# VectorE takes one maximum ahead of the last subtraction, at the end of contexts of odd number

## The chip, the cores and the metric

The kernel runs on one core of a Trainium2 chip. Its time is the device time of one execution in microseconds (us); lower is better. A core has five engines that run their own instruction streams and wait for one another by semaphores: TensorE (PE in the rows; PEld is its weight load), VectorE (DVE), ScalarE (ACT), GpSimd (POOL) and SyncE (SP), which here issues nearly all DMAs.

## The reference

A gated cross-attention block and a mixture of experts, each added to a residual stream. There are 16 contexts of 1500 keys, and 56 queries for each; 16 heads share each context.

```python
# x (16, 56, 128), context (16, 1500, 128), 16 heads of 64
xn = _ln(x, ln1_s, ln1_b);  cn = _ln(context, lnc_s, lnc_b)
q = xn @ Wq;  k, v = jnp.split(cn @ Wkv, 2, axis=-1)
k = jnp.concatenate((nk, k), axis=2);  v = jnp.concatenate((nv, v), axis=2)   # one null key and value
sim = jnp.einsum('bhid,bhjd->bhij', q * scale, k)
attn = jax.nn.softmax(jnp.where(mfull, sim, max_neg), axis=-1)
out = einsum('bhij,bhjd->bhid', attn, v)  ...  @ Wo
x = x + jnp.tanh(g_xattn[0]) * _ln(out, lno_s, lno_b)
# then, with h = layernorm(x): router scores, argmax over 8 experts, GELU feed-forward of the chosen one
x = x + jnp.tanh(g_ffn[0]) * ffn(h)
```

## The kernel before

The keys and values are never formed: the weights are folded into the queries, so that the scores are a product of the normalised context with 896 folded queries (16 heads x 56), and the output is a product of the probabilities with that same context. Floats are split into two fp16 halves (`zTh`/`zTl`, `qh`/`ql`, `PP` with its high and low part), and three products stand for one.

A context `b` is worked through in `NC` = 12 chunks of 125 keys. For a chunk:
- TensorE makes the scores in PSUM: `sim`, six matmuls of line 1238, into one of two pairs of banks of `S`;
- ScalarE takes the exponential in place (line 676) and then copies it rounded to fp16 to `PP` (line 681);
- VectorE subtracts that copy from the exponential, which gives the low half: `sub`, line 967. It signals `lo_done`;
- TensorE adds the chunk to the accumulator `A` in six matmuls of line 1259 (`pv`).

The chunks overlap: in step `c` of context `b`, TensorE makes the scores of chunk `c + 2`. In steps 10 and 11 these are chunks 0 and 1 of context `b + 1` (`ahead`). The scores of a chunk wait for `lo_done` of the chunk two before it, as they overwrite its banks.

For a stable softmax a bound of each query's largest score is wanted before its context starts. In steps 0 to 6 of context `b`, TensorE makes coarse scores of context `b + 1` for this, 21 matmuls of line 1298 (`aux`), three a step, which alternate between the two banks of `X`; VectorE takes the maximum of each: `reduce`, line 1033. Matmul `j` signals `mx_ready`, maximum `j` signals `mx_red`, and matmul `j` waits for maximum `j - 2`, which read its bank. Matmul 0 waits also for the transposed context (`zTh`, first half), and matmul 14 for its second half. GpSimd centres, scales and splits a context (`z_hi`, `z_lo`), in a stream with other work, and SyncE's queue has it transposed by DMA (line 369).

The order of work is written out by hand, on each engine by a `body(b, p, f)` for one context, with `p` = `b % 2`. Around the end of a context VectorE does: in step 11 half of the copy of the accumulator (`a_half`, line 1018, which waits for the context's last `pv`), then `sub` for chunk 1 of the next context; in step 0 of the next context three maxima (0 to 2), then `sub` for chunk 2. TensorE does in that time the scores of chunk 2, matmul 0 of line 1298, three matmuls of `pv`, matmul 1, three of `pv`, matmul 2, and then the scores of chunk 3. Behind contexts of even number from 2 on, TensorE makes in addition the output projection of two contexts ahead of that (`project`), in a bank of `X`, which VectorE reads in `take_y`.

`iterate` and VectorE's own lines run contexts -1, 0 and 1 as straight code, pairs of an even and an odd context in a hardware loop, and the last ones as straight code again. VectorE's loop takes contexts 2 to 11. The loop's branch thus stands behind an odd context.

Of the kernel before, what the change touches and what calls it, by code (L numbers as in the profile page):

```python
# [5 lines left out]
def gated_cross_attention_moe_kernel(nc, x, ctx, mask, cols, rows, Wq, Wkv, Wo, wr, w1, b1, w2, b2,  # L6
# [28 lines left out]
    DH = INNER // H  # L35
    NP = H // 2
    E, _, F = w1.shape
    FC = F // 128
    NC = 12
# [6 lines left out]
    NMX = 3 * RT  # L46
# [22 lines left out]
    with es:  # L69
# [226 lines left out]
        def ahead(b, c):  # L296

            return (b, c + 2) if c + 2 < NC else (b + 1, c + 2 - NC)
# [528 lines left out]
        def _(dve):  # L827
            ch = Chain(dve_step, dve.wait_ge)

            def stats(dst, src, n, done):  # L830
                for c in range(n):
                    ins = dve.bn_stats(dst[:, c, :], src[:, c, :])
                ins.then_inc(done, 1)
# [40 lines left out]
            def halves():  # L874

                dve.wait_ge(xt_copied, 3)
                ch.link(dve.tensor_copy(xTh[:, 0:GTOK], xT[:, 0:GTOK]))
                dve.tensor_tensor(xTl[:, 0:GTOK], xT[:, 0:GTOK], xTh[:, 0:GTOK], ALU.subtract).then_inc(xhl_done, 1)
# [42 lines left out]
            def residual(step):  # L921

                ts = slice(0, GT)
                y = y_s[:, ts, :]
                if step == 0:
                    dve.wait_ge(x8_small, 2)
                    ch.link(dve.tensor_tensor(y, y, wide8(mu8[:, 0:GT], GT), ALU.subtract))
                if step == 1:
                    ch.link(dve.tensor_tensor(y, y, wide8(rs8[:, 0:GT], GT), ALU.mult))
                if step == 2:  # L930
                    ch.link(dve.tensor_tensor(y, y, lno_s.unsqueeze(1).broadcast_to([TT, GT, D]), ALU.mult))
                if step == 3:
                    ch.link(dve.tensor_tensor(y, y, lno_b.unsqueeze(1).broadcast_to([TT, GT, D]), ALU.add))
                if step == 4:
                    dve.wait_ge(tanh_done, 1)
                    ch.link(dve.scalar_tensor_tensor(x_s[:, ts, :], y, gates[:, 0:1], x_s[:, ts, :], ALU.mult, ALU.add))
                if step == 5:
                    stats(st8, x_s[:, ts, :], GT, x8_stats)

            def tokens():  # L940

                ts = slice(0, GT)
                dve.wait_ge(x8_small, 3)
                ch.link(dve.tensor_tensor(xn[:, ts, :], x_s[:, ts, :], wide8(mu8[:, 0:GT], GT), ALU.subtract))
                dve.tensor_tensor(xn[:, ts, :], xn[:, ts, :], wide8(rs8[:, 0:GT], GT), ALU.mult).then_inc(xt_in, 1)
# [17 lines left out]
            def sub(b, c):  # L963

                k = c % PB
                dve.wait_ge(hi_done, NC * b + c + 1)
                dve.tensor_tensor(Pl[:, k, :].rearrange("p (a r) -> p a r", a=2),  # L967
                                  S[0:CK, 2 * (c % 2):2 * (c % 2) + 2, 0:HR],
                                  Ph[:, k, :].rearrange("p (a r) -> p a r", a=2), ALU.subtract).then_inc(lo_done, 1)

            def reciprocals(b):

                dve.wait_ge(tot_done, b + 1)
                dve.reciprocal(R7[:, :], tot7[:, :]).then_inc(r_done, 1)

            def take_y(b, bank):

                dve.wait_ge(y_ready, b)
                dst = y_s[:, :, :].rearrange("p t d -> p (t d)")
                lo_ = (b - 2) * (D // 2)  # L980
                v = dst[:, lo_:lo_ + D] if isinstance(b, int) else dst[:, bass.ds(lo_, D)]
                dve.scalar_tensor_tensor(v, X[0:TT, bank, 0:D], 1.0 / W_SCALE, NVb[:, :], ALU.mult,
                                         ALU.add).then_inc(y_done, 2)

            def queries(n, p, j, banks=X, early=False):

                if early:
                    dve.wait_ge(null_done, 2 * n + j + 1)
                else:
                    dve.wait_ge(qhi_done, n + 3)  # L990
                low_half(n, p, j, banks)

            def low_half(n, p, j, banks):

                dve.scalar_tensor_tensor(ql[:, p, j * HR:(j + 1) * HR], banks[:, j, 0:HR], rowmask[:, 0:1],
                                         qh[:, p, j * HR:(j + 1) * HR], ALU.mult,
                                         ALU.subtract).then_inc(qlo_done, 1)

            def query_hi(n, p):

                dve.wait_ge(q_ready, 2 * n + 2)
                dve.wait_ge(sim_done, NC * (n - 1))
                ch.link(dve.tensor_scalar(qh[:, p, HR:R], X[:, 1, 0:HR], rowmask[:, 0:1], rowbias[:, 0:1], ALU.mult,
                                          ALU.add))
# [8 lines left out]
            def a_half(b, b_ge1):  # L1013

                dve.wait_ge(pv_done, NC * b + NC)
                if b_ge1:
                    dve.wait_ge(an_done, b)
                dve.tensor_copy(Af[:, HR:R], A[:, 1, 0:HR]).then_inc(a2_copied, 1)

            def context_stats(n, p, ks, ld_value):  # L1020

                if ks[0] == 0:
                    dve.wait_ge(zc_done, n)
                    dve.wait_ge(ld_ctx[p], ld_value)
                for k in ks:
                    ins = dve.bn_stats(st[:, k, :], raw[:, p, k, :])
                if ks[-1] == NC - 1:
                    ins.then_inc(stats_done, 1)

            def reduce(nb, np_, j):  # L1030

                dve.wait_ge(mx_ready, NMX * nb + j + 1)
                dve.reduce_max(mx4[:, np_].rearrange("q k t -> q (k t)")[:, j:j + 1], X[:, j % 2, 0:KB],  # L1033
                               AX).then_inc(mx_red, 1)

            def body(b, p, f):
                nb, np_ = b + 1, 1 - p
                for c in range(NC):
                    if f["prep"]:
                        for j in range(3 * c, min(3 * c + 3, NMX)):  # L1040
                            reduce(nb, np_, j)
                    if c == 6 and f["prep"]:
                        dve.wait_ge(mx_red, NMX * (nb + 1))
                        dve.wait_ge(null_in, 16 * (nb + 1))
                        if f["prev"]:
                            dve.wait_ge(t7_done, nb)
                        dve.tensor_reduce(mneg[:, :], mx4[:, np_].rearrange("q k t -> q t k"), AX, ALU.max,
                                          negate=True).then_inc(mneg_done, 1)
                    if c == NC - 1 and f["main"] and f["prep"]:
                        a_half(b, f["tail"])  # L1050
                    if c == 9 and f["znext"] and f["main"]:
                        query_hi(b + 2, p)
                        low_half(b + 2, p, 1, X)
                    if c == 10 and f["znext"] and f["main"]:
                        queries(b + 2, p, 0)
                    if c == 11 and not f["main"]:
                        queries(b + 2, p, 1, early=True)
                    if c in STATS and f["load"]:
                        context_stats(b + 3, 1 - p, STATS[c], 16 * ((b - p) // 2 + 2 + p) if isinstance(b, int)
                                      else (b - p) * 8 + 32 + 16 * p)  # L1060
                    if (f["main"] and c + 2 < NC) or (f["prep"] and c + 2 >= NC):
                        sub(*ahead(b, c))
                    if c == 10 and not f["main"]:
                        queries(b + 2, p, 0, early=True)
                    if f["group"]:
                        if c == 0:
                            dve.wait_ge(y_done, NT)
                            stats(st8, y_s[:, 0:GT, :], GT, x8_stats)
                        if 2 <= c <= 4:
                            residual(2 * (c - 2))  # L1070
                            residual(2 * (c - 2) + 1)
                        if c == 7:
                            tokens()
                        if c == 9:
                            halves()
                        if c == 11:
                            route(0)
                    if c == 4 and f["tail"]:
                        reciprocals(b - 1)
                    if c == NC - 1 and f["y"]:  # L1080
                        take_y(b, 0)
# [408 lines left out]
```

## Time and profile before

| | us |
|---|---|
| median of 3 runs | 722.81 |
| lowest, highest | 722.08, 723.14 |
| the profiled execution | 722.68 |
| its span, first to last instruction | 720.9 |

Busy in the span: TensorE 681.9 us, VectorE 589.1, ScalarE 493.8, GpSimd 387.7. 1.8 us of the profiled execution lie outside the span. The contexts take from about 60 to 620 us; before them the weights are folded, behind them the experts follow. Times in the rows are counted from the span's start. An instruction's row gives its start and its duration, and in brackets the idle time of its engine ahead of it, with what ended it.

### The profile page before, as it was taken

What the parts mean: (1) busy time and instruction counts of PE and PEld (TensorE: products, weight loads), DVE (VectorE), ACT (ScalarE), POOL (GpSimd) and SP (SyncE); (2) the same over time, 40 slices, a digit from 0 to 9 for tenths busy, and PEclk for the clock granted to TensorE, in tenths of its full rate; (3) what the DMA queues carried; (4) which work ended last, traced back from release to release, by engine and by line L of the source; (5) the groups of instructions that cost most, each with busy time, mean ns of one, the idle gap of its engine ahead of it and who ended that gap; (6) DMA issues with size and microseconds to landing.
All of it is one profiled execution on the core that took longest, in us unless ns stands there. A gap on an engine that the chain in (4) does not pass through costs nothing.

```text
span 720.9 us, 14913 instructions
## 1 busy us (share of the span) xinstructions
PE 681.9 (95%) x5041; PEld 404.0 (56%) x5041; DVE 589.1 (82%) x1030; ACT 493.8 (68%) x622; POOL 387.7 (54%) x462
## 2 busy tenths in 40 slices
PE   2698999999999999999999999999999999799997
PEld 2545555546555554565456545654565455387886
DVE  3975979787979798979897988888887866868776
ACT  1406677766776777676767677667767777778885
POOL 5668195866464746564656465646464153837100
PEclk9758999999999999999999999999999999999999
DMA  5824081447161616160606060606121201010000
GB/s 157 188 72 43 16 115 58 100 73 78 38 71 43 87 26 84 28 87 26 87 26 87 26 87 26 87 26 87 26 44 26 44 30 56 27 27 2 15 2 15
DMA packets 73993, 40.33 MB, mean 56 GB/s; under 512 B 61310, under 2 KB 68502, under 8 KB 73958
## 3 DMA queue, kind: packets, MB, share of 16 engines
q1 hardware_dynamic: 73525, 39.77, 33.0%
q8 instruction: 21, 0.34, 0.2%
q10 hardware_dynamic: 432, 0.10, 0.1%
q14 instruction: 15, 0.11, 0.1%
HBM read 26.65 MB, written 0.52 MB: 38 GB/s over the span
## 4 chain that ended last, share of the span: by engine, by line
PE 74%; DVE 8%; ACT 6%; POOL 4%; DMA 4%; issue 3%; SPq 0%; DVEq 0%; ACTq 0%; POOLq 0%
PE S L1238 24%; PE A L1259 23%; PE X L1298 10%; PE S L1395 4%; PE A L1412 3%; ACT S L676 2%; ACT PP L681 2%; DVE PP L967 2%; DMA zTh<-z_hi 2%; DMA raw<-ctx_dram 2%; PE X L1412 2%; PE A L1181 1%; PE X L1308 1%; PE X L1325 1%; PE X L1326 1%
## 5 line engine op out<-in xcount | busy, mean ns | idle before, releaser
L676 ACT ACTIVATE S<-S,mb 125x896 f32<-125x896 f32 x192 | 187.6, 977 | 156.1 <-PE S L1238 153.9
L967 DVE TENSOR_TENSOR PP<-S,PP 125x896 f16<-125x896 f32 x192 | 208.2, 1085 | 62.4 <-ACT PP L681 62.2
L1033 DVE TENSOR_REDUCE mx<-X 128x1 f32<-128x500 f32 x336 | 215.7, 671 | 18.0 <-PE X L1298 11.4
L1259 PE MATMUL A<-PP,z_hi 125*128 125x448 f16 x768 | 208.2, 352 | 0.0
L681 ACT ACTIVATE PP<-S 125x896 f16<-125x896 f32 x192 | 175.7, 915 | 5.6
L1298 PE MATMUL X<-zTh,qh 128*128 128x500 f16 x336 | 130.3, 394 | 10.0 <-DVE mx L1033 6.0
L1259 PE MATMUL A<-PP,z_lo 125*128 125x448 f16 x384 | 123.7, 352 | 0.0
L1259 PEld LDWEIGHTS A<-PP,z_hi 125*128 125x128 f16 x768 | 75.0, 98 | 69.9
L477 POOL TENSOR_TENSOR An<-Af,Rb 128x896 f32<-128x896 f32 x16 | 33.3, 2080 | 134.5 <-DMA Rb<-r_scratch 134.5
L1238 PE MATMUL S<-qh,zTh 128*128 128x448 f16 x384 | 104.1, 352 | 1.0 <-DVE PP L967 1.0
L1238 PE MATMUL S<-qh,zTl 128*128 128x448 f16 x384 | 104.0, 352 | 0.0
L1238 PE MATMUL S<-ql,zTh 128*128 128x448 f16 x384 | 103.9, 352 | 0.0
L1298 PEld LDWEIGHTS X<-zTh,qh 128*128 128x128 f16 x336 | 44.1, 132 | 48.7 <-DVE mx L1033 13.8
L1238 PEld LDWEIGHTS S<-qh,zTl 128*128 128x128 f16 x384 | 37.5, 98 | 35.1
L1238 PEld LDWEIGHTS S<-ql,zTh 128*128 128x128 f16 x384 | 37.2, 97 | 35.5
L1259 PEld LDWEIGHTS A<-PP,z_lo 125*128 125x128 f16 x384 | 37.1, 97 | 32.5
L473 POOL TENSOR_TENSOR z_lo<-zf,z_hi 125x508 f16<-125x508 f32 (+1 forms) x31 | 50.1, 1616 | 5.0 <-POOL z_hi L467 4.4
L1238 PEld LDWEIGHTS S<-qh,zTh 128*128 128x128 f16 x384 | 35.0, 97 | 31.6 <-DVE PP L967 8.8
L793 ACT ACTIVATE S<-S,b1T 128x448 f32<-128x448 f32 x64 | 38.9, 607 | 9.9 <-PE S L1395 8.0
L458 POOL TENSOR_TENSOR zf<-zf,rs 125x1536 f32<-125x1536 f32 x15 | 41.3, 2752 | 2.4 <-POOL zf L453 2.1
L453 POOL TENSOR_TENSOR zf<-raw,mu 125x1536 f32<-125x1536 f32 x15 | 41.3, 2752 | 0.2
L798 ACT ACTIVATE early<-S 128x448 f16<-128x448 f32 x64 | 34.8, 543 | 3.2
(205 smaller groups left out, 1136.3 us busy)
## 6 DMA issues: line engine op xcount, KB each, us to landing
raw<-ctx_dram SPq DMA_DIRECT2D x16, 750.0 KB
Rb<-r_scratch SPq DMA_DIRECT2D x16, 448.0 KB, 3.5
wst<-in_w_dram SPq DMA_DIRECT2D x16, 256.0 KB, 3.3
early<-in_Wkv_dram SPq DMA_DIRECT2D x2, 512.0 KB, 14.3
early<-in_Wq_dram SPq DMA_DIRECT2D x1, 512.0 KB, 5.4
Wo_s<-in_Wo_dram SPq DMA_DIRECT2D x1, 512.0 KB, 11.7
zTh<-z_hi SPq DMA_TRANSPOSE x32, 4.0
zTl<-z_lo SPq DMA_TRANSPOSE x32, 3.6
```

The lines of the kernel that those rows point to most:

```text
L453: ins = pool.tensor_tensor(zf[:, :, :], raw[:, p], wide(mu[:, :]), ALU.subtract)
L458: ch.link(pool.tensor_tensor(zf[:, :, :], zf[:, :, :], wide(rs[:, :]), ALU.mult))
L473: pool.tensor_tensor(lo, z, hi, ALU.subtract).then_inc(done, 1)
L676: act.activation(s, s, ACT.Exp, bias=mb[:, p, c:c + 1]).then_inc(e_done, 1)
L681: act.activation(Ph[:, c % PB, :].rearrange("p (a r) -> p a r", a=2), scores_of(c), ACT.Copy).then_inc(hi_done, 1)
L793: act.activation(s, s, ACT.Gelu, scale=1.0 / W_SCALE, bias=b1T[:, FC * (n % E) + f:FC * (n % E) + f + 1]).then_inc(gf_done, 1)
L967: dve.tensor_tensor(Pl[:, k, :].rearrange("p (a r) -> p a r", a=2), S[0:CK, 2 * (c % 2):2 * (c % 2) + 2, 0:HR], Ph[:, k, :].rearrange("p ( ...
L1033: dve.reduce_max(mx4[:, np_].rearrange("q k t -> q (k t)")[:, j:j + 1], X[:, j % 2, 0:KB], AX).then_inc(mx_red, 1)
L1238: ins = mm(S[:, 2 * (c % 2) + a, 0:HR], z[:, p, c, :], q[:, p, a * HR:(a + 1) * HR], start=(n == 0), stop=(n == 2))
L1259: ins = mm(A[:, a, 0:HR], z[:, p, c, :], q[:, k, a * HR:(a + 1) * HR], start=(c == 0 and n < 2), stop=(c == NC - 1 and n >= 4))
L1298: mm(X[:, j % 2, 0:KB].rearrange("p (c k) -> p c k", k=CK), qh[:, np_, t:R:RT], zTh[:, np_, blk * KC:(blk + 1) * KC, 0:CK], start=True, st ...
L1412: ins = mm(YB[k % 3], gg[:, f, t * TT:(t + 1) * TT], w[:, e, 1, f * D:(f + 1) * D], start=(i == 0), stop=(i == 3 * FC - 1))
```

## The change

In contexts with `p` = 1 that have two contexts behind them (1, 3, ..., 13), VectorE takes maximum 0 of the next context's step 0 already in step 11, between the copy of the accumulator and the last `sub`. The next context's step 0 then begins with maximum 1. What the maximum reads, writes, waits for and signals is the same. The other engines' code is not touched.

```diff
+            def first(c, p, f):
+
+                return 1 if c == 0 and p == 0 and f["b_ge2"] else 0
+
             def body(b, p, f):
                 nb, np_ = b + 1, 1 - p
                 for c in range(NC):
                     if f["prep"]:
-                        for j in range(3 * c, min(3 * c + 3, NMX)):
+                        for j in range(3 * c + first(c, p, f), min(3 * c + 3, NMX)):
                             reduce(nb, np_, j)
...
                     if c == NC - 1 and f["main"] and f["prep"]:
                         a_half(b, f["tail"])
+                    if c == NC - 1 and p == 1 and f["main"] and f["znext"]:
+                        reduce(nb + 1, p, 0)
```

VectorE at the end of the loop's odd context (3, 5, 7, 9 and 11), before. `COPY Af<-A` is the half copy, `TENSOR_TENSOR PP<-S,PP` is `sub`, `TENSOR_REDUCE mx<-X` is a maximum. The rows behind the branch are the straight code that follows the loop; within the loop the same maxima stand at its top:

```order
262 L1018 COPY Af<-A 128x448 [waits an_done,pv_done]
263 L966 REGISTER_ALU
264 L967 TENSOR_TENSOR PP<-S,PP 125x896 [waits hi_done]
265 L1088 REGISTER_ALU
266 L1088 COMPARE_AND_BRANCH
267 L1033 TENSOR_REDUCE mx<-X 128x1 [waits mx_ready] x3
268 L967 TENSOR_TENSOR PP<-S,PP 125x896 [waits hi_done]
```

The same place with the change:

```order
261 L1018 COPY Af<-A 128x448 [waits an_done,pv_done]
262 L1032 REGISTER_ALU
263 L1033 TENSOR_REDUCE mx<-X 128x1 [waits mx_ready]
264 L966 REGISTER_ALU
265 L967 TENSOR_TENSOR PP<-S,PP 125x896 [waits hi_done]
266 L1094 REGISTER_ALU
267 L1094 COMPARE_AND_BRANCH
268 L1033 TENSOR_REDUCE mx<-X 128x1 [waits mx_ready] x2
269 L967 TENSOR_TENSOR PP<-S,PP 125x896 [waits hi_done]
```

One maximum, with the register instruction that makes the value it waits for, has moved from behind the branch to ahead of the subtraction; two are left behind it.

TensorE at the same place, which is the same before and after: the last `pv` of the odd context, the branch, the scores of chunk 2 and maximum matmul 0 with what it waits for.

```order
1022 L1259 MATMUL A<-PP,z_hi 128x448
1023 L324 REGISTER_ALU
1024 L324 COMPARE_AND_BRANCH
1025 L1238 MATMUL S<-qh,zTh 128x448 [waits lo_done]
1026 L1238 MATMUL S<-qh,zTh 128x448
1027 L1238 MATMUL S<-ql,zTh 128x448 x2
1028 L1238 MATMUL S<-qh,zTl 128x448 x2
1029 L1298 MATMUL X<-zTh,qh 128x500 [waits null_done,qlo_done,zth_in_first_odd]
1030 L1259 MATMUL A<-PP,z_hi 128x448 [waits hi_done,a2_copied,a_copied]
```

Nothing moved here; the maximum that VectorE takes first reads what row 1029 writes.

## Rows read from the trace of the kernel before

**Rows 1.** Page, busy time, share of the span and instructions of each engine
```profile
PE 681.9 (95%) x5041; PEld 404.0 (56%) x5041; DVE 589.1 (82%) x1030; ACT 493.8 (68%) x622; POOL 387.7 (54%) x462
```
**Rows 2.** Waits of TensorE's matmuls, 99 to 600 us: total, times, longest
```profile
PE X L1298 <- DVE mx L1033: 4.4, 7, 0.7
PE X L1298 <- DMA zTh<-z_hi: 2.2, 2, 1.5
```
**Rows 3.** Timeline of VectorE, boundary behind context 9: start, duration
```profile
417.78 1.09 DVE L967 TENSOR_TENSOR PP<-S,PP 125x896 f16<-125x896 f32 x1 [0.75 <-ACT PP L681]
419.07 0.62 DVE L1018 COPY Af<-A 128x448 f32<-128x448 f32 x1 [0.19 <-PE A L1259]
420.77 1.09 DVE L967 TENSOR_TENSOR PP<-S,PP 125x896 f16<-125x896 f32 x1 [1.08 <-ACT PP L681]
421.78 1.86 DVE L1033 TENSOR_REDUCE mx<-X 128x1 f32<-128x500 f32 x3
423.56 1.08 DVE L967 TENSOR_TENSOR PP<-S,PP 125x896 f16<-125x896 f32 x1
424.56 0.67 DVE L1033 TENSOR_REDUCE mx<-X 128x1 f32<-128x500 f32 x1
425.88 0.68 DVE L1033 TENSOR_REDUCE mx<-X 128x1 f32<-128x500 f32 x1
426.47 1.08 DVE L967 TENSOR_TENSOR PP<-S,PP 125x896 f16<-125x896 f32 x1
```
**Rows 4.** Timeline of TensorE, the same stretch
```profile
418.93 0.55 PE L1238 MATMUL S<-qh,zTh 128*128 128x448 f16 x2
...
420.07 0.38 PE L1298 MATMUL X<-zTh,qh 128*128 128x500 f16 x1
...
422.50 0.42 PE L1298 MATMUL X<-zTh,qh 128*128 128x500 f16 x1 [0.70 <-DVE mx L1033]
422.76 0.54 PE L1238 MATMUL S<-qh,zTh 128*128 128x448 f16 x2
...
423.90 0.38 PE L1298 MATMUL X<-zTh,qh 128*128 128x500 f16 x1
...
425.46 0.38 PE L1298 MATMUL X<-zTh,qh 128*128 128x500 f16 x1
```
**Rows 5.** Timeline of ScalarE, the rounded copy of chunk 2
```profile
421.62 0.92 ACT L681 ACTIVATE PP<-S 125x896 f16<-125x896 f32 x1
```
**Rows 6.** Timeline, copy and first maximum matmul behind contexts 3, 5, 7
```profile
206.43 0.62 DVE L1018 COPY Af<-A 128x448 f32<-128x448 f32 x1 [0.20 <-PE A L1259]
208.32 0.40 PE L1298 MATMUL X<-zTh,qh 128*128 128x500 f16 x1 [0.72 <-DMA zTh<-z_hi]
210.12 0.54 PE L1238 MATMUL S<-qh,zTh 128*128 128x448 f16 x2
...
277.31 0.62 DVE L1018 COPY Af<-A 128x448 f32<-128x448 f32 x1 [0.19 <-PE A L1259]
278.61 0.40 PE L1298 MATMUL X<-zTh,qh 128*128 128x500 f16 x1
...
348.19 0.62 DVE L1018 COPY Af<-A 128x448 f32<-128x448 f32 x1 [0.19 <-PE A L1259]
349.32 0.40 PE L1298 MATMUL X<-zTh,qh 128*128 128x500 f16 x1
```
**Rows 7.** DMAs issued ahead of the boundaries behind contexts 3 and 9: us to landing
```profile
zTh<-z_hi SPq DMA_TRANSPOSE x1, 4.1
...
zTh<-z_hi SPq DMA_TRANSPOSE x1, 3.2
```
**Rows 8.** Timeline of GpSimd and TensorE in context 2
```profile
137.25 2.13 POOL L503 TENSOR_TENSOR wl<-wst,wh 128x1024 f16<-128x1024 f32 x1
...
150.68 0.39 PE L1298 MATMUL X<-zTh,qh 128*128 128x500 f16 x1 [1.50 <-DMA zTh<-z_hi]
```

## Prediction

> **What bounds the kernel now.** I read the busy shares first: TensorE has a matmul in flight for 95% of the span, VectorE is busy for 82% [rows 1]. Next the waits of TensorE between 99 and 600 us, where the sixteen contexts are worked through: a matmul stood still behind a VectorE maximum seven times, 4.4 us in all, and behind a transposing DMA twice, 2.2 us [rows 2]. In this stretch TensorE otherwise runs without a gap, so a time saved counts only if it closes one of these stops. Then I read the boundary between context 9 and context 10, engine by engine. I count its times from the start of VectorE's copy of the accumulator, 419.07, and write +x for x us behind it.
>
> Before, VectorE [rows 3]: copy until +0.62; idle; last subtraction (chunk 1 of context 10) from +1.70 to +2.79, when ScalarE's rounded copy is there; three maxima from +2.71 to +4.57; subtraction of chunk 2 from +4.49. TensorE [rows 4]: the first maximum matmul starts at +1.00, the third at +3.43, since it writes the bank that the first maximum must have read. That maximum ended at 421.78 + 0.67 = 422.45, and the matmul started 0.05 later at 422.50. The scores of chunk 3 follow at +3.69. So a maximum whose data are long there waits behind a subtraction whose data come later, and TensorE waits for both. These stops are what the change is aimed at.
>
> **The change part by part.** It adds and removes no instruction that an engine computes with, no wait and no DMA. At seven boundaries (behind contexts 1, 3, 5, 7, 9, 11, 13) one maximum goes ahead of one subtraction on VectorE. Queued behind the moved wait are now this subtraction and, through it, TensorE's scores of chunk 3. No DMA queue is passed.
>
> How long the first maximum must wait: from the start of a maximum's matmul to VectorE's start on it I take 425.88 - 425.46 = 0.42 [rows 3, 4]. So:
> - first maximum: +1.00 + 0.42 = +1.42, until +2.09;
> - subtraction: 0.08 ahead of that end, as at 423.56 against 421.78 + 1.86 = 423.64 [rows 3]: +2.01 to +3.10, where it ended at +2.79;
> - scores of chunk 3: a subtraction that ended at 417.78 + 1.09 = 418.87 let the scores start at 418.93, 0.06 later [rows 3, 4]: +3.16. The third maximum matmul is no longer late: it can follow the first at +1.00 + 1.56 = +2.56 (425.46 - 423.90 [rows 4]), and is through before the scores.
>
> The scores stood at +3.69, so TensorE gains 0.53. What is late next is the subtraction itself: of the stop of 0.70 (by the modelled ends) a part stays.
>
> One step later: second and third maximum from +3.02 (1.01 behind the subtraction's start) to +4.28, subtraction of chunk 2 from +4.20, fourth maximum from +5.20 to +5.87, and the matmul that waits for it can start 0.05 later, +5.92. TensorE comes there at +3.16 + 1.14 + 1.56 = +5.86. So 0.06 is given back: **0.47 a boundary**, if the first maximum's data are on time. ScalarE's copy of chunk 2 ends at 421.62 + 0.92 = +3.47 [rows 5], before +4.20, and doesn't bind. In the steps behind, VectorE needs 1.00 + 1.86 less an overlap of 0.08 = 2.78 of each 2.91 (426.47 - 423.56), so it has 0.13 to spare in each. The loop's branch stands behind the subtraction as before, under its 1.09 us.
>
> If the first maximum's matmul starts by d later than +1.00, everything above moves by d, while in the kernel before it is hidden up to about 0.9, under the wait for ScalarE and the subtraction. So a boundary is worth **0.47 - d**. What sets d is the transposed context: TensorE's first maximum matmul waits for the DMA transpose. The boundaries one by one, from the copy's and the matmul's starts [rows 6]:
> - contexts 9, 11 and 13: matmul at +1.00 to +1.01, d = 0 (context 9's rows stand for the three): 3 x 0.47 = 1.41
> - context 7: 349.32 - 348.19 = 1.13, d = 0.13: 0.34
> - context 5: 278.61 - 277.31 = 1.30, d = 0.30: 0.17
> - context 3: 208.32 - 206.43 = 1.89, d = 0.89: the subtraction would end later than now, -0.42. Before, this lateness cost nothing: the scores still came at 210.12, +3.69 [rows 6]. The transpose landed 4.1 us behind its issue here, against 3.2 behind context 9 [rows 7] and up to 3.4 at the others.
> - context 1: d = 0 too, but 13 us later TensorE stops for 1.50 us until a transpose lands [rows 8]. That transpose waits for the split on GpSimd, which stands behind the expert split of 137.25 to 139.38 [rows 8], and this began before the boundary could shift it. The 0.47 turns into a longer stop: 0.
>
> Sum: 1.41 + 0.34 + 0.17 - 0.42 + 0 = **1.50 us**. Against the profiled execution: 722.68 - 1.50 = 721.18. The median of the runs shown is 722.81, 0.13 above the profiled one, so the same saving counts from there as 721.3; I keep 721.2. What a measurement can tell from no change is about 0.2%, 1.4 us.
>
> The unknown costs have both ends in rows. The start of the maximum behind its matmul is seen with VectorE already free. The first step could cost nothing where I took 0.06, which gives 0.53 a boundary, or it could cost more, which is the next rival. The delays d were seen in one execution only: context 3 could be on time (+0.89) and 5 and 7 as well (+0.43), or two more boundaries as late as context 3 (-1.8).
>
> **The rivals.**
> *VectorE sets the pace behind the boundary.* For it: VectorE has one maximum or another in hand nearly all the time, and its spare 0.13 in a step is small. If the steps can't be shortened, TensorE keeps only what VectorE keeps. Its subtraction of chunk 2 moves from +4.49 to +4.20, so a boundary is worth 0.29 - d: 3 x 0.29 + 0.16 - 0.01 - 0.60 = 0.42, that is 722.3. Against it: TensorE has waited nowhere for VectorE inside a context: the seven stops of [rows 2] are those at the boundaries behind contexts 0, 1, 5, 7, 9, 11 and 13. And the spare time is there in every step. A rule of the Trainium skill points the same way (Perfetto Trace Analysis, Identifying the Most-Contended Engine): it judges TensorE by its weight loads and the other engines by their busy share, and wants the engine with the highest such share relieved first. By 82% against 56% of weight loads [rows 1] that is VectorE, whose work here stays what it was, and then the time would stay at 722.7. The trace speaks against the rule here, as TensorE has no gap inside a context.
>
> *Context 3 is on time.* The late transpose was chance, not a part of the program. Then the boundary gives +0.47 instead of -0.42: 722.68 - 2.39 = 720.3. For it: no other landing of a first half behind an odd context took over 3.4. Against it: nothing before that boundary changes, so what delayed it can recur.
>
> *Slower: the transpose gates the subtraction.* Now VectorE's queue stands still until the transpose has landed, where before it worked on. From d = 0.47 on a boundary loses. If all six were as late as context 3, that is 6 x 0.42 = 2.5 lost: 725.2. Six delays together must pass 2.8 for any loss and 4.3 for a loss of 0.2%; in this trace they are 1.32. So it needs the transposes some 0.5 us later on average than here, and the chain that leads to them (reciprocals in the context before, two DMAs, GpSimd) runs as before.
>
> *It doesn't do what it says:* excluded as a case of its own, since the order of the instructions shows the swap at each of these boundaries.
>
> **How the numbers follow.** Forecast as summed, 721.2: 0.50, of which about 0.30 lies beyond 0.2% below the median and 0.20 within. Context 3 on time, 720.3: 0.18, all faster. VectorE's pace, 722.3: 0.20, all within 0.2%. Transposes late: 0.12, of it 0.09 slower by over 0.2% and 0.03 within. Together: faster 0.48, same 0.43, slower 0.09. The range runs from 719.9 (contexts 3 and 5 or 7 on time) to 723.1 (VectorE's pace, and one or two more late transposes); only the case of late transposes and the far ends of the others stay out.
>
> **What would show it right or wrong.** In the profile of the changed kernel, at the boundary behind context 9: the maximum about 1.42 behind the copy's start, the subtraction at about 2.01, the scores of chunk 3 at about 3.16 instead of 3.69. Behind context 3 the scores should come later than +3.69 if its transpose is late again. The stop on the transpose in context 2 should grow from 1.50 to about 2. Between a boundary and the next copy the distances should be those of before. It would be wrong if the maximum starts much later than 0.42 behind its matmul, if TensorE shows new stops behind VectorE's maxima inside even contexts, or if the first maximum matmul stands behind +1.5 at most boundaries.

## The result, and the profile after

The changed kernel is faster by 0.33%: 719.66 us as the median of 10 runs (719.15 to 722.12), the kernel before 722.55 in the same measurement (720.81 to 723.32). The ratio is 0.9967, with a 95% interval of 0.9956 to 0.9978, so by the ratio the change saves 2.4 us (0.0033 x 722.8), between 1.6 and 3.2. The two medians lie 2.9 apart; below, the ratio with its interval is used.

| | before | after |
|---|---|---|
| median, us | 722.55 | 719.66 |
| the profiled execution | 722.68 | 720.57 |
| its span | 720.9 | 718.8 |
| VectorE's busy time | 589.1 | 587.6 |

Nothing was taken off any engine. The page of the changed kernel, busy times (answers to [rows 1]):

```profile
PE 684.2 (95%) x5041; PEld 404.2 (56%) x5041; DVE 587.6 (82%) x1030; ACT 493.6 (69%) x622; POOL 387.7 (54%) x462
```

TensorE's waits between 99 and 600 us, total, times, longest (answers to [rows 2]):

```profile
PE X L1304 <- DMA zTh<-z_hi: 2.0, 1, 2.0
PE S L1244 <- DVE PP L967: 1.4, 7, 0.2
PE X L1304 <- DVE mx L1033: 0.7, 1, 0.7
PE X L1304 <- ACT PP L681: 0.5, 1, 0.5
```

Of seven stops of 0.7 us behind a maximum one is left. It is the one at the boundary behind context 0, which the change doesn't touch. In the place of the others stand stops of 0.2 behind the subtraction. The 1.50 us on the transpose in context 2 has become 2.0.

The boundary behind context 9, VectorE (start, duration; answers to [rows 3]):

```profile
417.14 0.62 DVE L1018 COPY Af<-A 128x448 f32<-128x448 f32 x1 [0.20 <-PE A L1265]
418.56 0.68 DVE L1033 TENSOR_REDUCE mx<-X 128x1 f32<-128x500 f32 x1 [0.80 <-PE X L1304]
419.16 1.08 DVE L967 TENSOR_TENSOR PP<-S,PP 125x896 f16<-125x896 f32 x1
420.16 1.25 DVE L1033 TENSOR_REDUCE mx<-X 128x1 f32<-128x500 f32 x2
421.33 1.08 DVE L967 TENSOR_TENSOR PP<-S,PP 125x896 f16<-125x896 f32 x1
422.33 1.86 DVE L1033 TENSOR_REDUCE mx<-X 128x1 f32<-128x500 f32 x3
424.11 1.08 DVE L967 TENSOR_TENSOR PP<-S,PP 125x896 f16<-125x896 f32 x1
```

TensorE in the same stretch (answers to [rows 4]):

```profile
418.15 0.38 PE L1304 MATMUL X<-zTh,qh 128*128 128x500 f16 x1
418.94 0.38 PE L1304 MATMUL X<-zTh,qh 128*128 128x500 f16 x1
419.72 0.38 PE L1304 MATMUL X<-zTh,qh 128*128 128x500 f16 x1
420.30 0.55 PE L1244 MATMUL S<-qh,zTh 128*128 128x448 f16 x2 [0.20 <-DVE PP L967]
...
421.44 0.38 PE L1304 MATMUL X<-zTh,qh 128*128 128x500 f16 x1
...
423.05 0.42 PE L1304 MATMUL X<-zTh,qh 128*128 128x500 f16 x1
423.31 0.54 PE L1244 MATMUL S<-qh,zTh 128*128 128x448 f16 x2
```

Counted from the copy, 417.14: the first maximum at +1.42, the subtraction at +2.02, the scores of chunk 3 at 420.30, which is +3.16 and was +3.69. VectorE no longer stands idle for 1.08 us behind its copy, but for 0.80. The third maximum matmul, which stood still for 0.70 us, now follows the second by 0.78 without a wait.

**What a boundary is worth** is read from the distance between two half copies. From one odd context's copy to the next even one's it was 34.58 to 34.59 us in the kernel before; the copy behind context 10 stands there at 453.66, 34.59 behind the 419.07 of [rows 3]. After:

```profile
417.14 0.62 DVE L1018 COPY Af<-A 128x448 f32<-128x448 f32 x1 [0.20 <-PE A L1265]
...
451.29 0.62 DVE L1018 COPY Af<-A 128x448 f32<-128x448 f32 x1 [0.20 <-PE A L1265]
```

This is 34.15, and 34.14 or 34.15 at the boundaries behind contexts 5, 7, 9 and 11: **0.43 to 0.44 a boundary**. Behind context 3 it is 34.21, with the first maximum matmul at +1.05. Over odd contexts from 3 on the distance is 36.29 or 36.30 in both kernels. Behind context 13 the first matmul came late:

```profile
558.02 0.62 DVE L1018 COPY Af<-A 128x448 f32<-128x448 f32 x1 [0.19 <-PE A L1265]
559.73 0.42 PE L1304 MATMUL X<-zTh,qh 128*128 128x500 f16 x1 [0.54 <-ACT PP L681]
560.19 0.68 DVE L1033 TENSOR_REDUCE mx<-X 128x1 f32<-128x500 f32 x1 [1.54 <-PE X L1304]
560.78 1.08 DVE L967 TENSOR_TENSOR PP<-S,PP 125x896 f16<-125x896 f32 x1
561.92 0.36 PE L1244 MATMUL S<-qh,zTh 128*128 128x448 f16 x1 [0.20 <-DVE PP L967]
```

The matmul stands at +1.71 (d = 0.71), the maximum at +2.17, the subtraction at +2.76, the scores at +3.90 instead of +3.69; the distance grew from 33.34 to 33.65. The profile names ScalarE as the one that ended the matmul's wait. What was late is the transpose, which landed 4.4 us behind its issue instead of 3.2 (its row stands in the last section): issued at 555.32, it landed at +1.66, 0.05 before the matmul started. In e3 and e4 below, where transposes are late by the edit, the matmul behind context 13 starts 0.05 behind the landing as well (+1.84 and +1.89, +1.92 and +1.96).

In sum, from the first to the last half copy: 594.17 - 99.29 = 494.88 before, 591.67 - 98.59 = 493.08 after, 1.80 us less. This is 0.38 over context 4, four times 0.44, 0.30 lost over context 14 and 0.04 over context 2. The start-up ahead of the first copy was 0.70 shorter, which the change can't cause, and the part behind the last was 0.40 longer; 1.80 + 0.70 - 0.40 = 2.1, the difference of the spans. The 0.40 lies in context 15. What it takes scatters from 36.7 to 37.2 us in the profiles of all kernels here: 36.8 before, 37.2 after, 36.9 when the changed kernel ran again (e1). So neither part belongs to the change, and this scatter wasn't looked into.

### The profile page after: what moved, and what is told of

The parts are those of the page before. It is cut to its first block, busy times and chain, and to the rows that moved or that the text cites. A ratio compares the mean times of both kernels' runs of the same rounds, so it can differ in the third digit from the quotient of the medians.

```text
span 718.8 us, 14913 instructions
## 1 busy us (share of the span) xinstructions
PE 684.2 (95%) x5041; PEld 404.2 (56%) x5041; DVE 587.6 (82%) x1030; ACT 493.6 (69%) x622; POOL 387.7 (54%) x462
## 4 chain that ended last, share of the span: by engine, by line
PE 75%; DVE 7%; POOL 6%; DMA 5%; ACT 3%; issue 2%; SPq 1%; DVEq 0%; ACTq 0%; POOLq 0%
PE S L1244 25%; PE A L1265 24%; PE X L1304 10%; PE S L1401 4%; PE A L1418 3%; DVE PP L967 3%; DMA early<-in_Wkv_dram 2%; PE X L1418 2%; POOL wl L503 1%; DMA zTh<-z_hi 1%; PE A L1187 1%; DMA Rb<-r_scratch 1%; PE X L1314 1%; ACT S L676 1%; PE X L1330 1%
## 5 line engine op out<-in xcount | busy, mean ns | idle before, releaser
L1244 PEld LDWEIGHTS S<-ql,zTh 128*128 128x128 f16 x384 | 37.2, 97 | 35.5
```

The lines of the kernel that those rows point to most:

```text
L1244: ins = mm(S[:, 2 * (c % 2) + a, 0:HR], z[:, p, c, :], q[:, p, a * HR:(a + 1) * HR], start=(n == 0), stop=(n == 2))
```

## The experiments

The theory: a boundary gives 0.43 - d, where d is how late the first maximum matmul starts beyond +1.00. Rivals were that VectorE's pace gives it back, that lateness of the transpose costs nothing or is hidden as before, and that the gain comes from elsewhere. e1 to e4 ran on one chip, e5 to e8 on a second and e9 to e12 on a third, each group beside runs of the kernel before; across the groups the ratios are to be compared. Times are medians; "over context n" is the distance between the half copies behind contexts n - 1 and n.

| kernel | median, us | ratio to before | 95% interval |
|---|---|---|---|
| e1, the change again | 720.58 | 0.9970 | 0.9952 to 0.9987 |
| e2, two maxima ahead | 724.71 | 1.0029 | 1.0013 to 1.0045 |
| e3, before, transposes swapped | 724.85 | 1.0028 | 1.0009 to 1.0047 |
| e4, changed, transposes swapped | 727.62 | 1.0068 | 1.0040 to 1.0095 |
| e5, changed, and behind context 0 | 719.75 | 0.9954 | 0.9934 to 0.9975 |
| e6, before, expert split moved | 720.96 | 0.9969 | 0.9950 to 0.9987 |
| e7, changed, expert split moved | 718.23 | 0.9929 | 0.9900 to 0.9957 |
| e8, e7 and behind context 0 | 719.10 | 0.9942 | 0.9921 to 0.9963 |
| e9, before, transpose issued earlier | 721.93 | 0.9989 | 0.9974 to 1.0003 |
| e10, changed, transpose earlier | 719.83 | 0.9966 | 0.9951 to 0.9980 |
| e11, e10 and expert split moved | 718.01 | 0.9939 | 0.9916 to 0.9963 |
| e12, e11 and behind context 0 | 717.08 | 0.9928 | 0.9905 to 0.9952 |

### e1: the changed kernel once more

Edit: none.

> The changed kernel once more, on the chip and in the hour of the next three. My theory: a boundary behind an odd context gives 0.43 us - d, d being how late the first maximum matmul starts against +1.00; context 1's gain is lost in the stop on the transpose in context 2. With all six others on time that is 2.6 us (ratio to before 0.9964), and each landing of about 4 us instead of 3.2 costs 0.7 to 0.9 of it. Rival (VectorE's pace): 0.29 - d a boundary, at most 1.7 us. In the profile: subtraction at +2.0, scores of chunk 3 at +3.16 where d = 0; copy to copy over an even context 34.15 instead of 34.58.

The gain is there again, 0.30%. Its profile has 34.14 or 34.15 over contexts 4, 6, 8 and 10, 32.91 over context 14 (33.34 before), and 34.36 over context 12, where d is 0.20: 34.58 - 0.43 + 0.20 = 34.35. So lateness struck at another boundary than in the kernel before (context 3 above all) and in the first profile of the changed kernel (context 13). It isn't tied to one boundary of the program.

### e2: two maxima ahead of the subtraction

```diff
-                return 1 if c == 0 and p == 0 and f["b_ge2"] else 0
+                return 2 if c == 0 and p == 0 and f["b_ge2"] else 0
...
                         reduce(nb + 1, p, 0)
+                        reduce(nb + 1, p, 1)
```

> Two maxima instead of one go ahead of the last subtraction. My theory, by the same sum: the second maximum's data are there at +1.79 + 0.42 = +2.21, so the subtraction starts at +2.80 and ends at +3.89, the scores of chunk 3 start at +3.95 (before: +3.69, with one maximum: +3.16). So a boundary loses 0.26 against the kernel before: over six boundaries 1.6 us slower than before, 4.1 slower than the change, and context 2's stop shrinks from 1.5 to about 1.2. Rival (what helps is that VectorE has fewer maxima left behind the boundary): faster than with one maximum, or the same.

VectorE and one row of TensorE behind context 9:

```profile
420.17 0.62 DVE L1018 COPY Af<-A 128x448 f32<-128x448 f32 x1 [0.19 <-PE A L1266]
421.59 1.47 DVE L1033 TENSOR_REDUCE mx<-X 128x1 f32<-128x500 f32 x2 [0.80 <-PE X L1305]
422.97 1.08 DVE L967 TENSOR_TENSOR PP<-S,PP 125x896 f16<-125x896 f32 x1
424.11 0.55 PE L1245 MATMUL S<-qh,zTh 128*128 128x448 f16 x2 [0.99 <-DVE PP L967]
```

The second maximum pushes the subtraction to +2.80 and the scores to 424.11 - 420.17 = +3.94, later than the +3.69 of before. The distance over context 10 is 34.84, a loss of 0.26, where the changed kernel gains 0.43. In the medians e2 is 4.1 us above e1, as expected, and 2.0 above the kernel before on the same chip (722.68), where 1.6 was expected. So what a boundary is worth follows from where the subtraction ends, and not from the number of maxima that are out of the way: one ahead wins, two lose.

### e3 and e4: the first matmul made late on purpose

In odd contexts the low half's transpose is issued ahead of the high half's, which the maximum matmul waits for. e3 does this in the kernel before, e4 in the changed one.

```diff
-            def turn(p, half):
+            def turn(p, half, low_first=False):
...
-                for z, zT, landed in ((z_hi, zTh, zth_in), (z_lo, zTl, ztl_in)):
+                pair = ((z_hi, zTh, zth_in), (z_lo, zTl, ztl_in))
+                for z, zT, landed in (pair[::-1] if low_first else pair):
...
-                    turn(p, 0)
+                    turn(p, 0, f["main"] and p == 1)
```

> The kernel before, but in odd contexts the transpose of the low half is issued ahead of that of the high half, so that the high half, for which the first maximum matmul waits, lands some 1.2 us later. My theory: d becomes 0.9 to 1.7; the kernel before hides 0.87 of it, and pays the rest: 0 to 0.8 a boundary, in all about 1.9 us slower than before (724.4). Rival (the transposes don't matter at these boundaries): the same as before.

> The same swap of the two transposes in the changed kernel. My theory: the change pays the whole of d, so with d over 0.87 it is 0.34 + 0.10 = 0.44 slower a boundary than e3_before_swap: over six boundaries 2.6 us slower than that one, about 4.5 slower than before (727). Rival: the change is worth its 2.6 us here as well, as the maximum is taken ahead whatever the transposes do.

e4 is 2.8 us above e3 (2.6 expected): with late transposes the change costs about as much as it gains with early ones. e3 itself is 2.2 above the kernel before on the same chip, where 1.9 was expected. The boundary behind context 9 in e3:

```profile
420.11 0.62 DVE L1019 COPY Af<-A 128x448 f32<-128x448 f32 x1 [0.20 <-PE A L1260]
...
421.81 1.09 DVE L968 TENSOR_TENSOR PP<-S,PP 125x896 f16<-125x896 f32 x1 [1.08 <-ACT PP L682]
...
422.30 0.40 PE L1299 MATMUL X<-zTh,qh 128*128 128x500 f16 x1 [1.02 <-DMA zTh<-z_hi]
...
424.10 0.54 PE L1239 MATMUL S<-qh,zTh 128*128 128x448 f16 x2
```

and in e4:

```profile
423.76 0.62 DVE L1019 COPY Af<-A 128x448 f32<-128x448 f32 x1 [0.19 <-PE A L1266]
...
425.76 0.40 PE L1305 MATMUL X<-zTh,qh 128*128 128x500 f16 x1 [0.83 <-DMA zTh<-z_hi]
426.20 0.68 DVE L1034 TENSOR_REDUCE mx<-X 128x1 f32<-128x500 f32 x1 [1.81 <-PE X L1305]
426.79 1.08 DVE L968 TENSOR_TENSOR PP<-S,PP 125x896 f16<-125x896 f32 x1
427.93 0.55 PE L1245 MATMUL S<-qh,zTh 128*128 128x448 f16 x2 [0.20 <-DVE PP L968]
```

In e3 the matmul comes at +2.19, but the subtraction still starts at +1.70, and only TensorE's own lateness is left (scores at +3.99). In e4 the matmul comes even earlier, at +2.00, and the subtraction at +3.03, because it stands in line behind the maximum (scores at +4.17).

The profiles of the two give the price at many values of d. The first column is where the first maximum matmul started, less 1.00. Numbers without a label come from the changed kernel and e4 (middle column) and from e3 (right column):

| d | over the even context, changed order | order of before |
|---|---|---|
| 0 | 34.14, 34.15 | 34.58, 34.59 (kernel before) |
| 0.05 | 34.21 | |
| 0.13, 0.30, 0.89 | | 34.59 each (kernel before) |
| 0.20 | 34.36 (e1) | |
| 0.31 | 34.47 (e8) | |
| 0.60 | 34.75 (e7) | |
| 0.98 to 1.00 | 35.16 | 34.67, 34.69 |
| 1.05 | 35.20 | |
| 1.19 | | 34.88, 34.89 |
| 1.35 to 1.38 | 35.54 | 35.04 |

With the changed order each microsecond of lateness costs a full one from the first on: 34.15 + d, within 0.02. With the order of before the first 0.88 are free (1.19 - 0.31 and 1.35 - 0.46 both leave 0.88 to 0.89, and at 0.89 the kernel before still took its 34.59), and only then it costs. The two cross at d = 0.43. One boundary of e4 lies off this, behind context 3, where the matmul was at +3.18 and the distance 37.54; TensorE's granted clock was at its lower level there for a while (last section).

### e5: the same swap behind context 0 too

```diff
-                return 1 if c == 0 and p == 0 and f["b_ge2"] else 0
+                return 1 if c == 0 and ((p == 0 and f["b_ge2"]) or f["second"]) else 0
...
-                    if c == NC - 1 and p == 1 and f["main"] and f["znext"]:
+                    if c == NC - 1 and (p == 1 or f["zero"]) and f["main"] and f["znext"]:
                         reduce(nb + 1, p, 0)
```

(`zero` and `second` are new flags for contexts 0 and 1.)

> The change also behind context 0, where the first maximum matmul stands at +1.01 as well and TensorE stops for 0.7 us. My theory: 0.43 more, as copy to copy over context 1 34.15 instead of 34.58, and the GpSimd chain that makes context 2 stop starts earlier by the same, so it isn't lost: 3.0 us below before. Rival (everything ahead of context 2's stop is absorbed there): context 1 is shorter by 0.43 and context 2 longer by 0.43, no gain over the change.

Over context 1 the distance is 34.15, where it was 34.59: the same 0.44 at a boundary that isn't even behind an odd context, only one without the output projection. Context 2 takes 36.22 with a stop of 1.9 us, so the two contexts together take 70.37, against 70.89 in the changed kernel's profile: the 0.44 isn't lost in the stop. The theory held, and the rival did not. As a median it stands where the changed kernel does (719.75 against 719.66 and 720.58). The interval of its ratio overlaps that of the change, so 0.44 more can't be told from the medians; the profile shows it.

### e6 and e7: the stop in context 2 taken away

The experts are split by GpSimd beside the contexts. Of context 1's two experts one is moved to the contexts at the end, and one of those behind them, so that GpSimd comes to the split of context 3's data sooner. e6 does this in the kernel before, e7 in the changed one.

```diff
-        EXPERTS_SPLIT = {0: (0, 1), 1: (2, 3), B - 2: (4, 5), B - 1: (6, 7)}
-        EXPERTS_LOADED = {0: (2, 3), 1: (4, 5), B - 2: (6, 7)}
+        EXPERTS_SPLIT = {0: (0, 1), 1: (2,), B - 2: (3, 4), B - 1: (5, 6)}
+        EXPERTS_LOADED = {0: (2, 3), 1: (4,), B - 2: (5, 6), B - 1: (7,)}
...
             normalise(1)
+            split_expert(7)
```

> The kernel before, with the split of expert 3 moved out of context 1 (experts 3 and 4 are split in context 14, 5 and 6 in context 15, 7 behind the last context). It leaves no work out. GpSimd has 4.3 us less ahead of context 3's split, so its transpose lands in time and TensorE's stop in context 2 (1.5 us in the profile before, 1.98 and more with the change) goes: copy to copy over context 2 36.26 becomes 34.58, 1.7 us or more below before. Rival (the stop comes from contention among the DMAs and not from GpSimd's order): it stays, no gain.

> The changed kernel with the same move of the experts. My theory: with the stop gone the boundary behind context 1 gives its 0.43 as well: copy to copy over context 2 34.15. So it lies 7 x 0.43 = 3.0 us below e6_exp_before, and 4.7 below before. Rival (the saving behind context 1 is lost elsewhere): 34.58 there, and 2.6 below e6_exp_before.

e6 alone is worth 0.31%. The matmul that stood still in context 2, maximum matmul 14, runs through in both. The copy behind context 1 and this matmul in e6:

```profile
131.91 0.62 DVE L1019 COPY Af<-A 128x448 f32<-128x448 f32 x1 [0.20 <-PE A L1260]
...
147.05 0.38 PE L1299 MATMUL X<-zTh,qh 128*128 128x500 f16 x1
```

It stands at +15.14, where it was at +16.81 in the kernel before (150.68, copy at 133.87), and in e7 at +14.70 (147.96, copy at 133.26), 0.44 closer. The transpose that it waits for is issued at +3.8 in e6 and was issued at +8.2 before, 4.4 us earlier, while its landing takes 8.1 us and took 8.5. So the stop went by GpSimd's order, and not because the DMA got faster.

The distance over context 2 is 34.58 in e6 and 34.14 in e7. So the boundary behind context 1 does give its 0.44 once nothing waits behind it, and in the changed kernel it was swallowed by the stop, as the prediction had it. From e6 to e7 are 2.7 us (3.0 expected). In the profiles it is 2.3: five boundaries of 0.44, 0.29 behind context 13, where d is 0.12, and a loss of 0.16 behind context 11 (34.75, d = 0.60).

### e8: e7 with the swap behind context 0

Edit: that of e5 on top of e7.

> Both: the change behind contexts 0, 1, 3, ..., 13, and the experts moved. My theory: 8 x 0.43 = 3.4 below e6_exp_before, some 5.1 below before (717.4): the fastest of all. Rival: as e7_exp_after.

This missed: 719.10, no faster than e7. The profile has 34.14 over context 1 and 34.15 over context 2, as wanted, but 35.17 over context 4, 34.26 over context 10 and 34.47 over context 12. Behind context 3 the matmul stood at +2.01:

```profile
202.91 0.62 DVE L1019 COPY Af<-A 128x448 f32<-128x448 f32 x1 [0.20 <-PE A L1266]
...
204.92 0.40 PE L1305 MATMUL X<-zTh,qh 128*128 128x500 f16 x1 [0.84 <-DMA zTh<-z_hi]
```

The excess over 34.15, 1.02 + 0.11 + 0.32 and 0.07 over context 6, is 1.5 us of lateness, again by 34.15 + d; context 14 has 0.18 more (33.08 against the 32.90 of e5). Whether the swap behind context 0 itself brings such lateness, or chance did, was open. e9 to e12 are for that.

### e9 and e10: the transpose issued earlier

If lateness of the high half's transpose is what eats the gain, an earlier issue must bring it back, and must be worth nothing in the kernel before, where it is hidden. SyncE's queue waited until GpSimd had both halves split before it issued either. Now GpSimd signals the high half by itself, and SyncE issues its transpose then.

```diff
-                    wait_ge(split1_done, b + 3)
-                    turn(p, 0)
+                    for z, zT, landed, s_, v in ((z_hi, zTh, zth_in, split1h_done, b + 2),
+                                                 (z_lo, zTl, ztl_in, split1_done, b + 3)):
+                        wait_ge(s_, v)
+                        sp.dma_start_transpose(zT[:, p, 0:ZC, :],
+                                               z[:, p, 0:ZC, :].rearrange("p c d -> p (c d)")).then_inc(landed[p][0], 16)
...
-                    split(b + 2, p, 0, split1_done)
+                    split(b + 2, p, 0, split1_done, split1h_done, 1)
```

> The kernel before, with the transpose of the high half issued as soon as GpSimd has made that half (about 2.1 us earlier, a semaphore between the two halves), so that d is 0 at every boundary. My theory: the kernel before hides any d up to 0.87 under its subtraction, so this is worth nothing: scores of chunk 3 at +3.69, copy to copy 34.58, the same time as before. Rival (the early transpose frees the whole chain): faster than before.

> The changed kernel with the same early transpose. My theory: the first maximum matmul stands at +1.01 behind all seven odd contexts, also where an instruction fetch makes a landing late, so d = 0 everywhere: six times 0.43 = 2.6 below e9_early_before, and 0.2 to 0.5 below the change alone in the mean (its d summed to 0.75 and 0.20 in two profiles). Rival: d is set by something else than the transpose's issue, and stays spread.

The issue moved from about 2.5 us ahead of the copy to about 4.9. e9 can't be told from the kernel before (0.9989, interval up to 1.0003), with 34.58 or 34.59 over contexts 4 to 12 of even number, and the scores at +3.69. e10 is 2.1 us below it in the medians, where 2.6 was expected, and 2.8 between the first and the last half copy of the profiles. In its profile every first maximum matmul behind an odd context stands at +1.00 or +1.01, and contexts 4, 6, 8, 10 and 12 all take 34.14. The other half of the forecast, 0.2 to 0.5 below the change alone, can't be seen: e10's ratio is 0.9966, those of the change alone 0.9967 and 0.9970. So that the earlier issue takes the lateness away rests on the profiles. TensorE's waits in e10, 99 to 600 us:

```profile
PE X L1308 <- DMA zTh<-z_hi: 1.6, 1, 1.6
PE S L1248 <- DVE PP L971: 1.4, 7, 0.2
PE X L1308 <- DVE mx L1037: 0.7, 1, 0.7
```

What is left is what was left in the changed kernel, without the late boundary.

### e11 and e12: all of it together

e11 is e10 with the expert split of e6; e12 adds the swap behind context 0 of e5.

> Early transpose, the change, and the experts moved (so context 2's stop is gone). My theory: seven boundaries of 0.43, none late: 3.0 below the experts' move alone (720.96), 718.0 or a little less; its profile has 34.15 over every even context. Rival: as e7_exp_after, 718.2, with late boundaries left.

> The same with the change behind context 0 as well. e8_exp_ctx0 measured 719.1, above e7_exp_after's 718.2; by its profile it was late at contexts 3, 11, 9 and 13 (d summed to 1.6). My theory: that was lateness, not the step behind context 0; without it this is 0.43 below e11_early_exp: 717.6, the fastest of all. Rival (the step behind context 0 costs something later): at or above e11_early_exp.

e11: 718.01, as expected, with 34.14 or 34.15 over contexts 2 to 12 of even number. e12: 717.08 (716.88 to 718.9), the fastest kernel here, 0.72% below the one before and 2.8 us below the changed one by the ratios (0.9928 and 0.9967). All seven stops on a maximum are gone, and both on the transpose; TensorE's waits in e12, 99 to 600 us:

```profile
PE S L1249 <- DVE PP L972: 1.6, 8, 0.2
```

With early transposes the swap behind context 0 gives 34.14 over context 1 and brings no lateness behind contexts 3 to 13. This is one profile, but by it e8's excess was lateness that the earlier issue removes, and not a fixed price of the swap behind context 0. The medians of e11 and e12 differ by 0.9, their intervals overlap widely; the 0.44 of that swap rests on the profiles.

## Why the prediction was right

The forecast was faster by 1.5 us, at 721.2; it is faster by 2.4. The kind of result and the mechanism were right. The size was off in one term of the sum, the lateness, and the case that the prediction held at 0.18, context 3 on time with 2.39 us, is the one that came. That 2.39 meets the measured 2.4 so closely is luck: it took each boundary at 0.04 too much, and took off 0.43 for lateness behind contexts 5 and 7 that did not come again. The 1.5 of the forecast lies just below the measured interval of 1.6 to 3.2.

- **What bounds the kernel.** Right. TensorE's stops fell, VectorE's work stayed, and the time followed TensorE. The reading of the busy shares by which the time would stay did not come: the kernel gained 0.33% with VectorE busy at the same 82%. The Trainium skill (Perfetto Trace Analysis, Identifying the Most-Contended Engine) isn't contradicted by this, since the prediction used only half of what the page says of TensorE: it judges that engine's headroom by MFU, the matmul work done as a share of the peak, beside the weight loads. MFU was left out. A single step shows what it would say, as an estimate from the rows: in 2.91 us TensorE has twelve matmuls of 448 columns and three of 500, 6876 columns, which at one column a cycle of the granted 2.4 GHz are 2.87 us. So TensorE is full inside a context, and VectorE, with 2.78 of the 2.91 by the prediction's sum, is a little less so; the shares of 82% and 56% hide this.
- **The boundary, first step.** Right to 0.01: maximum at +1.42, subtraction at +2.02 (predicted +2.01), scores of chunk 3 at +3.16. It gained 0.53.
- **The step behind.** The subtraction of chunk 2 stands at +4.19 (predicted +4.20), the matmul behind the fourth maximum at +5.91 (+5.92). Given back are 0.09 to 0.10 rather than 0.06, as the distance between the copies fell by 0.43 to 0.44 and not by 0.47. The rows show where: 0.05 by the wait for the fourth maximum, as summed, and 0.04 right behind it. The matmul that had waited takes 0.42 instead of 0.38, and the scores follow it 0.26 later (423.05, 423.31) and not 0.22, as they do behind the same matmul before (425.46, 425.68). The third maximum matmul had the same 0.42 and 0.26 while it waited (422.50, 422.76 in [rows 4]). The sum had no term for this; over six boundaries it is 0.2 us.
- **d costs one to one in the new order, and is hidden up to 0.9 in the old.** Right, by e3 and e4: 34.15 + d against 0.88 hidden. The threshold is 0.43 instead of 0.47.
- **Which boundaries are late.** This is the step that failed: "nothing before that boundary changes, so what delayed it can recur". The sum took the lateness of one execution, 0.13, 0.30 and 0.89 behind contexts 7, 5 and 3, as that of the program. In the changed kernel's profile these were 0.01, 0.01 and 0.05, and context 13, counted at d = 0, was late by 0.71; in e1's profile it was context 11, by 0.20. In total lateness was 1.32 in the profile of before, 0.77 and 0.20 in these two. Six boundaries at 0.43 give 2.6 less the lateness, and the sum took off 1.32. What it is on average isn't known: the measured 2.4 would leave 0.2, but its interval of 1.6 to 3.2 is wider than that. The profile of one execution showed how large such a delay can be, but not where it comes or how often.
- **Context 1 gives nothing.** Right: the stop, which begins 15.3 us behind the copy and not 13 as written, grew from 1.50 to 1.98, the distance over context 2 went from 36.26 to 36.30, and with the stop gone (e6 to e7) the 0.44 appears.
- **VectorE sets the pace**, held at 0.20. It did not: no stop behind a maximum inside even contexts, and 0.43 instead of 0.29 a boundary.
- **Transposes late**, held at 0.12. Its mechanism is real: e4, where d is 1.00 to 1.38 at four of the six boundaries, is slower than e3 by 2.8 us. Its condition wasn't met.
- **The range**, 719.9 to 723.1, had its low end named as contexts 3 and 5 or 7 on time; that gives at most 2.7, and 719.9 takes all six. By the ratio the time is 720.4 on the scale of the runs shown (0.9967 x 722.81), inside; the median itself, 719.66, lies 0.24 below it. With all six on time the prediction's own terms give 2.8, so the low end had no room for the scatter of a median beneath it.

## What to carry to other kernels

In a queue that is worked in order, put the instruction whose data are there first ahead, and price it by when the other one ends, since here one maximum ahead gained 0.43 us and two lost 0.26. A wait that is moved ahead turns lateness that was hidden (0.88 us of it here) into time one to one; where such an instruction waits for a DMA, issue the DMA earlier first, which was worth nothing in the old order and left no boundary late in the three profiles of the new one (e10 to e12). Delays that one execution shows at one place belong in the range and not in the sum, unless something in the program puts them there: look at a second execution before pricing them.

## What the runs showed of the hardware

**A landing that takes 4.1 to 4.4 us instead of 3.2 to 3.4.** Of 56 transposes of the high half behind odd contexts, in the profiles of eight kernels, 53 landed within 3.2 to 3.4 us, and three took 4.1 to 4.4: behind context 3 before, behind context 13 after, and behind context 3 in e8. Just these three have a DMA that fetches instructions (queue q8) within 0.5 to 1.5 us after the issue. Landings with the earlier issue (e9 to e12) and behind the swapped transposes (e3, e4) aren't among the 56. The DMA view of 2 us behind context 13's issue after:

```profile
q8 instruction: 1, 0.02, 4.1%
issues: line engine op xcount, KB each, median us to landing
zTh<-z_hi SPq DMA_TRANSPOSE x1, 4.4
```

and of before, behind context 3:

```profile
q8 instruction: 1, 0.02, 4.2%
...
zTh<-z_hi SPq DMA_TRANSPOSE x1, 4.1
```

Fetches that came 3.5 to 4.3 us after the issue went with ordinary landings, but these had landed by then. Two that came 2.7 us after it, in e3 and e12, went with ordinary landings too (3.2 and 3.05 us). e4 has one more of the first kind: behind context 3 a fetch comes 0.8 us after the issue of the low half's transpose, which goes first there. It lands after 3.5 us instead of 3.2, and the high half's is issued 2.1 us behind it instead of 1.3, which is most of why that matmul stood at +3.18. This is a coincidence in four of four cases, and no run changed the fetches alone, so it isn't shown as the cause. The other part of the lateness came with the time of the issue, which varied from 1.9 to 2.7 us ahead of the copies behind contexts 3 to 13.

**The clock after a stop.** In e1's profile the stop of 1.92 us on the transpose in context 2 ends at 151.15. From 151.8 to 155.2 the granted clock is 0.50, the lower level of 1.2 GHz, and then 1.00 again, 2.4 GHz. Context 2 took 37.93 us instead of 36.3. Columns: stretch, length, busy time of TensorE, its weight loads, VectorE, ScalarE and GpSimd, TensorE's granted clock, DMA share, GB/s:

```profile
151.80:155.20 3.40, 3.40 (x11) 1.33 (x10) 2.24 (x4) 1.68 (x2) 2.31 (x1) 0.50 0.04 3
150.00:158.00 8.00, 6.85 (x27) 3.35 (x28) 4.97 (x8) 2.59 (x3) 3.93 (x2) 0.79 0.26 73
158.00:166.00 8.00, 8.00 (x89) 4.68 (x87) 7.17 (x19) 5.79 (x7) 6.27 (x6) 1.00 0.03 8
```

In the changed kernel's profile the stop was 1.98 us, in e5's 1.89, and the clock stayed at 1.00 in both. The changed kernel's:

```profile
150.00:158.00 8.00, 7.98 (x43) 4.23 (x44) 7.27 (x12) 4.38 (x5) 2.98 (x2) 1.00 0.18 59
```

e4 has the same behind a stop of 2.00 us at its boundary after context 3: the clock is 0.50 from 209.9 to 213.3, 0.86 over 208 to 220 us. So about the same stop is followed by the lower clock in two profiles and not in two others, and in e1 it cost 1.6 us. No profile without such a stop has a lower clock between 99 and 600 us. The twelve runs of e1 spread from 717.68 to 723.51, and the three slowest (722.45 and more) have the lowest mean clock of the span, 0.972 to 0.976 against 0.977 to 0.980; the runs of e12, which has no such stop, spread from 716.88 to 718.9, but there are only six. This fits, but what decides whether the clock falls stays open.
